# Query and first scores of cross attention's first batch placed inside the last two steps of the attention loop

**Trace summary.** How to read it: one execution, slowest core, us unless ns; L and a number is a source line. 1 busy time by engine, 2 the same in 40 slices (tenths; PEclk the granted TensorE clock), 3 DMA queues, 4 the chain that set the end, 5 groups by cost and what they waited for, 6 DMA issues and landing times.

```text
span 900.2 us, 15351 instructions
## 1 busy us (share of the span) xinstructions
PE 843.4 (94%) x4956; PEld 690.0 (77%) x4956; DVE 670.5 (74%) x1328; ACT 500.2 (56%) x1324; POOL 543.0 (60%) x544
## 2 busy tenths in 40 slices
PE   4799999999999999999999999999999967889986
PEld 3688888888888888888888888888888743555554
DVE  7646877678777868686878677767788769888963
ACT  2645566666565656575656656665656425444431
POOL 0456776767675767585867667676776617343320
PEclk9899999999999999999999999999999999999999
DMA  8501011001100110101010111100000000000000
GB/s 252 146 24 47 14 48 47 25 24 36 37 24 24 36 40 21 48 25 36 12 48 24 36 30 43 36 24 25 24 28 21 0 1 1 1 25 12 13 24 23
DMA packets 26782, 31.67 MB, mean 35 GB/s; under 512 B 2624, under 2 KB 15168, under 8 KB 26704
## 3 DMA queue, kind: packets, MB, share of 16 engines
q1 hardware_dynamic: 26704, 30.70, 11.3%
HBM read 28.59 MB, written 2.10 MB: 34 GB/s over the span
## 4 chain that ended last, share of the span: by engine, by line
PE 81%; DVE 9%; issue 4%; POOL 3%; ACT 2%; DMA 0%; SPq 0%; POOLq 0%; DVEq 0%; ACTq 0%
PE bank L546 6%; PE bank L544 6%; PE bank L545 6%; PE bank L611 6%; PE bank L612 6%; PE bank L601 6%; PE bank L586 6%; PE bank L574 6%; PE bank L505 4%; PE bank L507 3%; PE bank L506 3%; PE bank L555 3%; PE bank L563 3%; PE bank L595 3%; PE bank L533 2%
## 5 line engine op out<-in xcount | busy, mean ns | idle before, releaser
L1582 POOL TENSOR_TENSOR qr<-qs,cst 128x512 f32<-128x512 f32 x64 | 83.1, 1298 | 152.8 <-ACT qs L945 152.8
L544 PE MATMUL bank<-wq_hi,hT_hi 128*128 128x512 f32 x256 | 110.5, 431 | 0.0
L953 ACT ACTIVATE eq<-qs,qmx 128x128 f32<-128x128 f32 x256 | 99.7, 399 | 14.0 <-DVE qmx L1259 14.0
L945 ACT ACTIVATE qs<-bank 128x512 f32<-128x512 f32 x64 | 38.2, 598 | 123.1 <-PE bank L546 123.1
L611 PE MATMUL bank<-wo_hi,oF 128*128 128x512 f32 x256 | 104.6, 409 | 1.3 <-ACT oF L978 1.3
L546 PE MATMUL bank<-wq_hi,hT_lo 128*128 128x512 f32 x256 | 101.8, 398 | 0.0
L1259 DVE TENSOR_REDUCE qmx<-qs 128x4 f32<-128x512 f32 x64 | 43.8, 685 | 77.8 <-ACT qs L945 77.7
L612 PE MATMUL bank<-wo_lo,oF 128*128 128x512 f32 x256 | 101.5, 397 | 0.0
L545 PE MATMUL bank<-wq_lo,hT_hi 128*128 128x512 f32 x256 | 100.9, 394 | 0.0
L505 PE MATMUL bank<-wkv_hi,hT_hi 128*128 128x256 f32 x256 | 87.4, 341 | 7.3 <-DVE wkv_lo L1217 2.8
L1575 POOL TENSOR_TENSOR qswap<-qs,cst 128x256 f32<-128x256 f32 x128 | 91.7, 739 | 0.0
(11 more groups left out here) (187 smaller groups left out, 2361.0 us busy)
## 6 DMA issues: line engine op xcount, KB each, us to landing
raw<-in_Wq SPq DMA_DIRECT2D x32, 256.0 KB, 2.8
raw<-in_Wo SPq DMA_DIRECT2D x32, 256.0 KB, 2.6
xs<-in_x SPq DMA_DIRECT2D x8, 256.0 KB, 4.5
raw<-in_Wk SPq DMA_DIRECT2D x16, 128.0 KB, 2.3
raw<-in_Wv SPq DMA_DIRECT2D x16, 128.0 KB, 2.8
ctx_sb<-in_ctxT SPq DMA_DIRECT2D x4, 512.0 KB, 7.0
out_x<-fin SPq DMA_DIRECT2D x8, 256.0 KB, 2.0
raw<-in_AT SPq DMA_DIRECT2D x4, 256.0 KB, 2.6
```

Of the source, the lines that this page charges most:

```text
L544: pe.matmul(Qp[:, :], hi[c], wq_hi[k % 2][:, c, :], start=(c == 0), stop=False)
L953: op = act.activation(eq[:, g, :], qs[:, g, :], ACT.Exp, bias=qmx[:, g:g + 1], accum_out=qsm[:, g:g + 1])
```

**Starting point.**

- median of 3 runs: 903.79 us
- profiled execution: 902.41 us, its span 900.2 us
- busy in the span: PE, DVE, ACT, POOL: 94%, 74%, 56%, 60%
- granted TensorE clock, mean of the span: 0.985

**Computes.**

```python
x = x + attention(layernorm(x), Wq, Wk, Wv, Wo)         # 32 query heads on 8 key heads, D = 128
x = x + cross_attention(layernorm(x), ctx, ctx, ...)    # 16 heads of 8 channels, 32 projected keys
x = x + mixture(layernorm(x), A_w, B_w, Wq_w, keys)     # 64 experts of rank 8, the best 16 weighted by softmax
```

```python
q = Wq @ query + bq;  k = (Wk @ key + bk) @ proj_k;  v = (Wv @ value + bv) @ proj_v
prob = softmax(einsum('bdhn,bdhk->bhnk', q, k) / sqrt(8), -1)
out = Wm @ einsum('bhnk,bdhk->bdhn', prob, v) + bm
```

**Modification.**

`query(0)`, `query(1)`, the scores of tiles 0 and 1, the copies of both queries, the maxima and the exponentials of both tiles, and the norms of batches 0 and 1 get places in the turns N, N+1 and N+2 of the attention loop; the second loop leaves them out. The bodies of the functions are the same (they move up in the file). The new order, engine by engine:

```diff
 # TensorE, attention loop
                 transpose_p(n - 2)
+            if n == N + 1:
+                xscores(0, 0)
...
             if steps(n, 2):
                 mix(n - 2)
+            if n == N:
+                query(0)
+            if n == N + 1:
+                query(1)
+                xscores(0, 1)
...
-        query(0)
         for s in range(B + 3):
-            if attends:
+            if 1 <= s < B:
                 xscores(s, 0)
...
-            if s + 1 < B:
+            if 1 <= s < B - 1:
                 query(s + 1)
...
-            if attends:
+            if 1 <= s < B:
                 xscores(s, 1)
 # ScalarE, attention loop
+            if n == N:
+                copy_query(0)
             if steps(n, 2):
                 copy_o(n - 2)
+            if n == N + 1:
+                xexp(0)
...
             if n == N - 1:
                 rsqrt2(0)
+            if n == N + 1:
+                copy_query(1)
+            if n == N + 2:
+                xexp(1)
         rsqrt2(1)
 # VectorE, attention loop
             if steps(n, 0):
                 max_q(n)
+            if n == N:
+                normalise2(0)
             if steps(n, 1):
                 decay_q(n - 1)
+            if n == N + 2:
+                xmax(1)
             if steps(n, 2):
                 join(n - 2)
             if steps(n, 3):
                 residual(n - 3)
+            if n == N + 1:
+                xmax(0)
...
             if n == N:
-                normalise2(0)
+                normalise2(1)
         variance(1)
-        normalise2(1)
 # GpSimd, attention loop
             if steps(n, 1):
                 normalise_p(n - 1)
+            if n == N:
+                pool.wait_ge(w_ps, N - B)
+                pool.wait_ge(hms_ok, 1)
+                pool.wait_ge(kvx_ok, 2)
+                own_keys(0)
```

More of the change, by code:

```diff
@@ L640, in router_matrix, with query, xscores @@
             mm.then_inc(router_ps, 1)
+        def query(b):
+            pe.wait_ge(h2_ok, b + 1)
+            if b >= 2:
+                pe.wait_ge(vbT_ok, b - 1)
+            elif b == 1:
+                pe.wait_ge(qx_ok, 1)
+            else:
+                pe.wait_ge(q_ok, N)
+            pe.matmul(b_query[:, :], wqT, h2[:, b % 2, :], start=True, stop=True).then_inc(qx_ps, 1)
+        def xscores(b, i):
+            t = NT * b + i
+            pe.wait_ge(qx_ok, b + 1)
+            pe.wait_ge(kbd_ok, b + 1)
+            if t == 0:
+                pe.wait_ge(qrT_ok, N)
+            if t == 1:
+                pe.wait_ge(qdT_ok, N)
+            if t >= 2:
+                pe.wait_ge(xsub_ok, t - 1)
+            pe.matmul(b_scores[t % 2][:, :], qx[:, b % 2, i * P:(i + 1) * P],
+                      kbd[:, b % 2, :, :].rearrange("p h k -> p (h k)"), start=True, stop=True).then_inc(xs_ps, 1)
         pe.wait_ge(ident_in, 16)
@@ L703, in _ @@
                 decays(m_turn, 0)
[L705 to L726, removed]
         def xtranspose(t):
@@ L985, in rsqrt2, with copy_query, xexp @@
             act.activation(y2[:, of], ln2[:, of], ACT.Exp, scale=-0.5).then_inc(y2_ok, 1)
+        def copy_query(b):
+            act.wait_ge(qx_ps, b + 1)
+            if b >= 2:
+                act.wait_ge(xs_ps, NT * (b - 1))
+            act.activation(qx[:, b % 2, :], b_query[:, :], ACT.Identity, bias=bq).then_inc(qx_ok, 1)
+        def xexp(t):
+            act.wait_ge(xsub_ok, t + 1)
+            act.activation(ex[:, t % 3, :, :], ex[:, t % 3, :, :], ACT.Exp).then_inc(xexp_ok, 1)
         rsqrt(0)
@@ L1079, in rsqrt3 @@
             act.activation(y3[:, :], ln3[:, :], ACT.Exp, scale=-0.5).then_inc(y3_ok, 1)
[L1081 to L1089, removed]
         def copy_xt(b, i):
@@ L1136, in copy_zT @@
             act.activation(zgT_hi[:, :, :], b_z[:, :].rearrange("p (c t) -> p c t", c=C), ACT.Copy).then_inc(zT_ok, 1)
-        copy_query(0)
         for s in range(B + 3):
@@ L1361, in context_keys, with xmax @@
                                   kvb[:, a, :].unsqueeze(1).broadcast_to([P, B, XK]), ALU.add).then_inc(kvx_ok, 1)
+        def xmax(t):
+            dve.wait_ge(xs_ps, t + 1)
+            dve.tensor_reduce(xmx[:, t % 2, :], b_scores[t % 2][:, :].rearrange("p (h k) -> p h k", h=XH), AX.X,
+                              ALU.max).then_inc(xmax_ok, 1)
+            dve.wait_ge(xmax_ok, t + 1)
+            if t >= 3:
+                dve.wait_ge(xt_ps, t - 2)
+            dve.tensor_tensor(ex[:, t % 3, :, :], b_scores[t % 2][:, :].rearrange("p (h k) -> p h k", h=XH),
+                              spread(xmx[:, t % 2, :], XK), ALU.subtract).then_inc(xsub_ok, 1)
         dve.memset(krT[:, :, 0:WIN], 0.0).then_inc(pads_ok, 1)
@@ L1535, in _ @@
                 normalise3(fa)
+            if 1 <= s < B:
+                xmax(NT * s + 1)
             if attends:
-                xmax(NT * s + 1)
                 xsum(NT * s)
@@ L1622, in normalise_k, with own_keys @@
             pool.tensor_tensor(ek[:, :, :], ek[:, :, :], spread(krz[:, :], D), ALU.mult).then_inc(knorm_ok, 1)
+        def own_keys(b):
+            if b >= 2:
+                pool.wait_ge(xs_ps, NT * (b - 1))
+            pool.tensor_tensor(kbd[:, b % 2, :, :], kvx[:, 0, b, :].unsqueeze(1).broadcast_to([P, XH, XK]),
+                               spread(hms[:, :], XK), ALU.mult).then_inc(kbd_ok, 1)
         pool.wait_ge(consts_in, 16)
@@ L1658, in _ @@
                     rotate_k_sin(m)
[L1660 to L1664, removed]
         def own_values(b):
@@ L1683, in lo_h3T @@
                                ALU.subtract).then_inc(h3T_lo_ok, 1)
[L1685 to L1688, removed]
         for s in range(B + 2):
```

**Effect.** Run time stayed within half a per cent, down by 0.37%.

The changed kernel takes 900.35 us (median of 6 runs, 897.55 to 900.8) against 903.32 us for the kernel before beside it (6 runs, 901.48 to 904.8): a ratio of 0.9963, 95% interval 0.9945 to 0.9981, so faster, by 0.19 to 0.55%. The forecast was 901.3 us, between 899.7 and 903.1. The profiled execution took 900.8 us, its span is 898.6 us.

What follows compares the result with a forecast made beforehand. Near the seam the order of work, not one full engine, sets the time: 5.3 us less the new waits leaves 1.4 to 2.2, a high-rate projection adds up to 1.6; taken as 2.5, giving 901.3 us, 8 in 10 between 899.7 and 903.1.

Steps and rivals of the forecast that it cites:

- The work between the last variance term and the first sum: At the seam: nearly all 5.3 us between these two would go, as the sum can follow the variance term at once.
- The last step's chain: ScalarE copies the query ahead of the mixed heads' copy and last window exponential, so this chain starts about 1.2 us later.
- The first scores ahead of a projection: On TensorE, scores placed before an output projection cost 0.9 us at the high rate, 1.7 at the low one.
- The last projection would wait: The widening copy waits behind the first exponential, and the last output projection with it: 1.0 us.
- The order alone: At the seam, 5.3 us less 1.2, 1.0 and 0.9 to 1.7 leaves a gain of 1.4 to 2.2 us.
- A projection at the high rate: On TensorE, a projection of eight matmuls falling at the high rate adds up to 1.6 us of gain.
- The slower side: TensorE stays low through second query, its scores and both projections: some 3 us more, 905.4 us; chance of slower 0.06.

**Why the prediction was right, and where its sum was off.**

The seam is the place where the attention loop drains and the loop over the batches starts; times at it are counted from ScalarE's widening copy of step 61, and its end is VectorE's norm of batch 2. The main cause: of the 3.38 us that the change gains at the seam (3.20 us at the end of the traces; the medians, 903.32 and 900.35 us, differ by 2.97), 1.82 us is the order of the work and about 1.6 us is TensorE's clock, which stayed high through the output projection of step 62. With TensorE's idle holes filled by extra matmuls in both kernels, so that both ran at the full clock there, the changed order led by 1.82 us; filling alone brought the old order 1.58 us and the new one 0.02. This rests on one trace of each kernel; the medians of the filled kernels, 901.74 and 900.04 us, lie 1.7 us apart, but the 12 runs of each spread over 6 and 7 us, so the totals alone do not prove it.

- **The work between the last variance term and the first sum would leave the serial path, 5.3 us.** Right. The gap shrank from 5.49 to 0.08 us, 5.41 us. With only the maxima and exponentials of the first two tiles put back, it was 2.73 us again, the norm of batch 2 stood 1.65 us behind the changed kernel, and the kernel took 904.6 us, more than the seam explains: the rest was lost behind it.
- **The last step's chain would start 1.2 us later, behind the query's copy on ScalarE.** Right but for the size: 1.02 us. With the copy put behind the window exponential, the exponential was 1.02 us earlier and so was the norm of batch 2 (1.01 us), though the kernel took 900.12 us, which can't be told from the changed one's 900.35.
- **The first scores ahead of a projection would cost 0.9 us at TensorE's high rate.** Too small. Between transposes and mix they cost 1.49 us with the clock high in both kernels (3.83 against 2.34 us): 0.86 us of matmul, and about 0.6 us more, most of it a wait. The scores wait for two semaphores here, the query's copy, which ended at 725.73, and the keys, which GpSimd makes behind the last normalisation, at 728.28, in 1.05 us; TensorE's scores followed at 729.43. The prediction had these keys nowhere. GpSimd sat idle for 7.66 us ahead of that normalisation; whether keys made there would save the wait was not tried.
- **The last projection would wait 1.0 us for a widening copy behind the first exponential.** Right: 1.08 us (from mix to projection 3.45 instead of 2.37 us). With the exponential put back, the last variance term came 1.00 us earlier.
- **The order alone would be worth 1.4 to 2.2 us.** It was 5.41 - 1.02 - 1.49 - 1.08 = 1.82 us. With the scores at the high rate, as they ran, the prediction's own terms give the upper end, 2.2; that 1.82 lies inside is luck in part, as the lower end was meant for scores at the low rate and covered the wait for the keys.
- **A projection at the high rate would add up to 1.6 us.** This term was taken too small: the forecast of 2.5 us holds a part of it, and nearly all came (1.58 us). The projection of step 62 took 0.43 us for a matmul before and 0.23 after.
- **The slower side, a low rate through queries, scores and both projections,** did not come. Its mechanism shows in small elsewhere: with the hole of the old order ahead of that projection filled and nothing moved, the projection gained 1.57 us and a low stretch fell on the second query and the scores instead, which gave 1.69 us back; that kernel took 903.87 us against 903.89.

Why filling the holes brought the new order nothing: its only low stretch at the seam, at 741 to 744.6, lies behind the first sum of exponentials, on matmuls for which VectorE, busy at the time, did not have to wait. The second low stretch of the old order, at 743 to 747, lies there too, and filling cost or gained nothing there either: from the first sum to the norm of batch 2 it is 8.22 to 8.23 us in both orders, filled or not. What cost the old order 1.58 us was the low stretch ahead of that sum. Whether a low stretch ahead of the sum would cost the new order less is not shown, as none fell there.

Extra matmuls that compute nothing of use kept the granted clock at 1.00 from 715 to 755 us in both orders, where it had fallen to 0.5 to 0.6 without them. The Trainium skill, "TensorE: Matmul & The Clock Gate", section "What's actually happening", says that the engine's default state is the throttled one and that activity releases it. The traces agree in this.

Why the seam's gain reached the end: the 3.38 us at the norm of batch 2 is 3.42 us at the fifth of VectorE's eight last additions (`fin`, one for each batch) and 3.20 us at the last. The small loss lies in the tail between these two, where the low stretches of TensorE fall in different places in the two traces: between 865 and 870 and between 885 and 890 before, between 875 and 885 and between 890 and 895 after.

Left open: how often the low stretch falls on that projection in the kernel before. Each kernel was profiled once. With the new order of TensorE the projection ran at the high rate in all four traces; of the old order with nothing filled there is one trace. Of 25 further runs of the kernel before, two took 899.3 and 898.9 us at a mean clock of 0.996, faster than the changed kernel's median; the other 23 had 0.982 to 0.990 and took 901.3 to 905.1 us.

**What to carry to other kernels.**

Where a pipeline drains, read how long the serial stretch behind the last producer is, and move ahead of it all that doesn't need that producer; then count, engine by engine, what each moved piece is put in front of, and who makes its operands (here the keys, most of 0.6 us). To value such a move on TensorE, fill its holes in both versions, so that the order is compared at one clock; a difference of a few us can be half clock, as it was here. Judge small steps from a mark inside the trace rather than by the total: a step worth 1.0 us at the seam did not show in the time of its kernel.

**What the runs showed of the hardware.**

The idle time just ahead of a stretch did not decide the clock alone. TensorE was idle for 2.32 us ahead of the transposes of step 63 before and ran low behind it (clock 0.53 to 0.60); after the change it was idle for 2.49 us at the same place and ran at the full clock. Filling that one hole in the old order did not do away with the loss: of two low stretches at the seam one was left, and it lay some 10 us behind the first hole, where it cost 1.69 us on other matmuls.

The same work behind the seam does not always take the same time. From the fifth to the last `fin`, more than 100 us behind all edits, it took 41.37 us in the kernel before, 41.59 with the one hole filled, 41.45 with all filled, 41.59 in the changed kernel and 41.50 with its holes filled, but 43.05 with the maxima and exponentials put back and 42.96 with the query's copy put behind the window exponential. So a trace can win or lose 1.5 us at a place that its edit does not touch; whether the edit or the single execution decides it is not shown.
